# A twelve-sublayer decoder on one core: softmax exponentials moved behind the transposes, a second softmax and a head sum moved to TensorE

## The chip, the core and the metric

The kernel runs on one NeuronCore of one Trainium2 chip. The metric is device time in microseconds (us), the median of three runs. TensorE (PE) multiplies matrices into eight PSUM banks, VectorE (DVE), ScalarE (ACT) and GpSimd (POOL) work elementwise, and SyncE (SP) issues the loads and stores. Each engine runs its own instructions in the order in which the program wrote them; engines wait for each other by semaphores.

## The reference

Eight sequences of 128 tokens with 128 features pass through four layers of three sublayers each. After each sublayer comes `x = layernorm(x + sublayer(x))`, without gain or bias. The context has 77 tokens a sequence. The sublayers, by the names that the kernel uses:

- l0a: linear attention of test-time-training form, on a LayerNorm of x; l0x: cross-attention with 16 heads of 8 and a mask on the context; l0f: 8 experts of width 512 with GELU, the best two by a gate.
- l1a: gated linear attention; l1x: cross-attention whose temperature comes from a small GELU network on statistics of the scores; l1f: 8 experts with ReLU.
- l2a: causal self-attention with rotary positions; l2x: cross-attention with two softmaxes; l2f: 8 heads of 64 whose values and outputs mix five experts.
- l3a: self-attention with batch statistics over all eight sequences; l3x: cross-attention; l3f: a linear map on 6-bit quantised values.

What l2x computes matters most here:

```
attn  = softmax(q @ k.T * SCALE)                 # per head, over the 77 context tokens
gate  = 0.5 * mean(g) + 0.5 * max(g)             # one number a sequence and head
attn2 = softmax(gate * attn)
attn  = w * attn2 + (1 - w) * attn
out   = (attn @ v) @ w_proj + b_proj
```

and of l2f the last line, in which five experts' outputs are summed over the heads that chose them:

```
out = einsum('bthe,bthk,ekd->btd', mask_o, attn, Wo)
```

## The kernel before

**Two streams.** The batch is cut into two streams of four sequences (`GROUP`). Both run the same stages; stream 0 leads, and each stream has four PSUM banks, `bank(0)` to `bank(3)`. For each stage and engine a generator (`l0x_pe`, `l0x_act`, ...) yields after every few instructions. `TURNS` is a string of 0s and 1s for each engine: the engine takes the next piece of stream 0 or of stream 1, as the string says. So the order on an engine is fixed when the program is written, and a piece that waits holds up both streams' later pieces on that engine. l3a needs batch statistics of both streams, so the program has two parts, and the second has its own strings.

**A cross-attention stage.** A stage has 8 units; a unit is 8 of the 16 heads of one sequence. For each unit PE makes the scores (`scores`, L464) into banks 0 and 1, DVE subtracts each row's maximum (`shift`, L481 and L482), ACT takes the exponential in place (`attend_act`, L580, 616 columns), and PE turns the unit, four heads at a time, into bank 2 (`turn_half`, L494). ACT copies each half to `PT` (`keep_half`, L502), and PE multiplies it with the values (L521) and, for the sums, with a constant table (L527) into bank 3 (`values`). After two units ACT makes the reciprocals of the sums as exp(-ln) (`keep_rec`, L537 and L538), and DVE scales (`normalise`, L544). `attend_pe`, `attend_act` and `attend_dve` run this in half steps. l0x, l1x, l2a and l3x use it.

**l2x before.** After the first exponential DVE sums the rows, makes `scale1` (gate over sum), forms the second softmax's argument (L1751), takes its maximum (L1752), and ACT runs 8 exponentials of 77 columns with accumulated sums (L1702). DVE scales the result (L1761), POOL scales the first softmax (L1785) and adds the two (L1792), and only then PE turns the mixture. The values need no sums there.

**l2f before.** For each of four sequences POOL multiplies the heads' outputs with four experts' shares (L2118), ACT does the fifth (L1983), DVE sums over the 8 heads (L2067 for four experts, L2069 for the fifth), PE turns the sums (L1913), ACT keeps them, and PE applies the output weights.

**LayerNorm.** `sum_stats` and `norm_apply` on DVE (L399, L401, L414) with `norm_rstd` on ACT between (L407, L408); `norm_apply` signals `x_ready` once, after its four blocks, and `turn_x` (L423) on PE turns the four blocks.

**Tables.** ACT needs another set of function tables for GELU than for exp and ln. l0f and l1x load the sets by hand around each group of GELUs; where an instruction of the other stream stands in between and wants the other set, a load is put in before it:

```
act.preload_act_table_set("gelu_and_others")          # L1003
for t in range(TILES):
    ...
act.preload_act_table_set("natural_log_exp_and_others")  # L1012
```

**Loads.** SP issues them all at the start (`load_all`): x, all constants, the first weights, rows, context, mask, three small weight tables, then the large weights in four cuts. l0a waits for whole tables, and DVE first makes five casts (`once_dve`).

Of the kernel before, what the change touches and what calls it, by code (L numbers as in the profile page):

```python
# [32 lines left out]
def columns(pieces):  # L33

    at, n = {}, 0
    for name, width in pieces:
# [21 lines left out]
W128_CUTS = ["l0f_w1", "l0f_w2", "l1a_wq", "l2a_wq"]  # L58
# [9 lines left out]
CON, CON_N = columns([("ident", 128), ("row0", 128), ("hm16", 16), ("hq4", 4), ("hm4", 4), ("low", 128), ("up", 128),  # L68
                      ("sup", 128), ("incl", 128), ("causal", 128), ("scan", 512), ("tie8", 64), ("tie5", 25), ("pick", 128),
# [3 lines left out]
def constants():  # L73
# [3 lines left out]
    def put(name, a):  # L77
# [77 lines left out]
            "0100000100000000000000000000000001010101000011110101010101010101010101010101010101010101101111111111"  # L155
            "0111000111101111110101110010000000010010010000100001000100010110111111110110001100000110000001010101"
            "0101001101010100101001000101110010011110010111010101111011000010100101010101011001110101111010001100"
            "1110000010111111111001101001001000011000000110010101010011001010100100000000010001000100000101011101"
            "1100111011111101110011101010001011000011110011111111010101010101010101010101010000001011110010101111"
            "0101010101111100111101110110010111100001111001000000111110000110100010000000111000001111000000000011"  # L160
            "11000111100001111111000011111111000001011101111111111111001"),
        (
            "001100101011000010111001000010010010010001110101010101001101010101011000110110111111101")),
    "act": (
        (
            "0101001000000000000100001101010101010101011101111101100110111000000100001000101000000000010011011110"
            "1111011000100000100110010011001001111001001100100101100101111001101011110101100000100000011101011000"
            "1101101101001110000000001001001011101011111100101000010011000010000100010001100000110111010110110110"
            "0101011000010010010010111011101111011111110111011111110101001100110101111110000110011010100010001000"
            "0100101011101100111111110111101000101001100110011010000100010110000100010001011010111000010000000001"  # L170
            "1001010001111001101011110100101011110000100000100111111111111111111100001001"),
        (
            "001011010010011010001000100001010101101001011001101010010101011011110111101")),
    "dve": (
        (
            "0101000000000000000001101100110101010101010101001001011101111011011101111010100000101010101011001010"
            "0101100111011011000010000001000000100010010010000001010100000010110111001110101101010100101000111101"
            "1101010111010111111100001011011011010011011000010010101100111100110010111001111111010101010110010000"
            "0110001100010000110001100001100101011010011001001110000001010101010101000111010101010100101010001101"
            "11010101010101010111001"),  # L180
        (
            "000111001011001100101010001010101010110101001101")),
    "pool": (
        (
            "0101001100000111110000000001111111110000011111000000000000000011111000001111100001100000001100110001"
# [2412 lines left out]
```

## Time and profile before

| what | us |
|---|---|
| median of three runs (960.57 to 963.5) | 961.12 |
| the profiled execution | 965.51 |
| its span, first to last instruction | 963.7 |
| PE busy in the span (76%) | 734.6 |
| DVE busy (65%) | 629.7 |
| ACT busy (56%) | 539.0 |
| POOL busy (20%) | 194.2 |

Stages end, by the last of the four multiplies of `norm_apply`, about here: stream 0's l0a at 67 us, l0x 121, l0f 229, l1a 287, l1x 399, l1f 450, l2a 539, l2x 649, l2f 793, l3a 872, l3x 924, l3f 944; stream 1's, in the same order, at 86, 184, 318, 374, 468, 520, 605, 749, 845, 876, 942 and 961 us.

A profile is one execution. The busy time of an engine is the time in which at least one of its instructions ran. The granted clock (PEclk) is the share of PE's full 2.4 GHz that it was given; it has two levels, 0.5 (1.2 GHz) and 1.0, and a stretch's figure is a mean over time.

### The profile page before, as it was taken

Reading aid. Unit: us, or ns where it says so; the run is one execution under the profiler, and the core shown is the slowest. Engines: PE = TensorE matmul, PEld = TensorE weight load, DVE = VectorE, ACT = ScalarE, POOL = GpSimd, SP = SyncE. Lnnn points to the kernel's source line nnn. Section 1 sums busy time; section 2 is a strip of 40 time slices with the busy share of each in tenths; the row PEclk is TensorE's granted clock in tenths of the full one; section 3 lists DMA queues with packets and bytes.
Section 4 is the critical chain, followed back from the end, with each engine's and each line's share of the span. In section 5 each row is a group of like instructions: output and inputs, shape, how many; then the busy total and the mean of one; then the engine's idle time right before and its main releaser. Section 6 shows DMA issues by size and latency. Waiting matters only on the chain.

```text
span 963.7 us, 15033 instructions
## 1 busy us (share of the span) xinstructions
PE 734.6 (76%) x5704; PEld 508.6 (53%) x5715; DVE 629.7 (65%) x1319; ACT 539.0 (56%) x1181; POOL 194.2 (20%) x180
## 2 busy tenths in 40 slices
PE   0999999889797688699898866677557846568951
PEld 0797656556574276357465434343336534445741
DVE  3456443312445954965756786889998999847676
ACT  1355488866795655576454466555655545335730
POOL 6002000000201011000101112434645454503000
PEclk9999799999798758699999977657567767579975
DMA  8300000000000000000000000000000000000000
GB/s 338 164 2 2 1 1 1 1 1 1 1 1 1 0 1 2 1 1 2 1 1 2 1 1 2 0 1 1 0 1 1 1 1 0 1 0 1 2 1 22
DMA packets 2071, 13.55 MB, mean 14 GB/s; under 512 B 248, under 2 KB 400, under 8 KB 1488
## 3 DMA queue, kind: packets, MB, share of 16 engines
q1 hardware_dynamic: 2000, 12.59, 3.3%
q8 instruction: 46, 0.75, 0.3%
q14 instruction: 25, 0.20, 0.1%
HBM read 12.06 MB, written 0.52 MB: 13 GB/s over the span
## 4 chain that ended last, share of the span: by engine, by line
PE 47%; DVE 30%; ACT 12%; issue 8%; DMA 1%; POOL 1%; SPq 0%; DVEq 0%; ACTq 0%; POOLq 0%
PE PS L494 7%; PE PS L464 4%; PE PS L521 4%; PE PS L987 4%; PE PS L973 3%; DVE mx L481 3%; PE PS L527 3%; DVE SP L2091 2%; DVE X L414 2%; ACT L1003 1%; ACT L1012 1%; DVE E L482 1%; PE PS L1486 1%; PE PS L698 1%; PE PS L1499 1%
## 5 line engine op out<-in xcount | busy, mean ns | idle before, releaser
L502 ACT ACTIVATE PT<-PS 77x512 f32<-77x512 f32 (+1 forms) x160 | 93.1, 587 | 82.2 <-PE PS L494 81.7
L494 PE MATMUL PS<-con,E 128*77 128x128 f32 (+1 forms) x608 | 107.7, 309 | 36.1 <-POOL E L1792 22.2
L494 PEld LDWEIGHTS PS<-con,E 128*77 128x77 f32 (+1 forms) x608 | 77.5, 163 | 80.1 <-issue 32.6
L481 DVE TENSOR_REDUCE mx<-PS 128x8 f32<-128x616 f32 (+1 forms) x80 | 70.4, 879 | 45.7 <-PE PS L469 15.2
L447 POOL TENSOR_TENSOR SP<-KT,con 128x308 f32<-128x308 f32 (+1 forms) x40 | 30.4, 791 | 328.5 <-ACT KT L622 179.3
L464 PE MATMUL PS<-SP,QT 32*128 32x308 f32 (+1 forms) x320 | 76.5, 568 | 21.7 <-DVE w L482 13.0
L521 PE MATMUL PS<-PT,VS 77*32 77x128 f32 (+1 forms) x1280 | 72.5, 316 | 10.2 <-DVE ONT L544 7.8
L973 PE MATMUL PS<-XT,w 128*128 128x512 f32 x128 | 66.5, 629 | 12.7 <-ACT E L1009 6.5
L952 DVE SCALAR_TENSOR_TENSOR Y<-PS,SP,Y 128x128 f32<-128x128 f32 x128 | 36.0, 345 | 48.4 <-PE PS L987 36.0
L580 ACT ACTIVATE E<-E 128x616 f32<-128x616 f32 (+1 forms) x64 | 50.7, 793 | 18.0 <-DVE E L482 16.7
L482 DVE TENSOR_TENSOR E<-PS,mx 128x616 f32<-128x616 f32 (+1 forms) x60 | 54.8, 913 | 2.1
L527 PE MATMUL PS<-PT,con 77*32 77x128 f32 (+1 forms) x1024 | 55.4, 291 | 0.0
L521 PEld LDWEIGHTS PS<-PT,VS 77*32 77x32 f32 (+1 forms) x1280 | 36.3, 122 | 31.1 <-issue 20.8
L1287 POOL TENSOR_TENSOR PT<-QT,con 128x256 f32<-128x256 f32 x16 | 10.9, 704 | 193.2 <-DVE QT L1228 189.0
L464 PEld LDWEIGHTS PS<-SP,QT 32*128 32x128 f32 x320 | 27.8, 207 | 41.5 <-issue 37.5
L414 DVE TENSOR_SCALAR X<-Y,mv,rstd 128x128 f32<-128x128 f32 x96 | 30.5, 383 | 12.9 <-ACT rstd L408 12.8
L973 PEld LDWEIGHTS PS<-XT,w 128*128 128x128 f32 x128 | 21.7, 194 | 32.4 <-ACT E L1009 11.9
L544 DVE TENSOR_TENSOR ONT<-PS,REC 128x128 f32<-128x128 f32 x32 | 9.2, 286 | 39.1 <-ACT REC L538 39.1
L407 ACT ACTIVATE rstd<-mv,eps_col 128x4 f32<-128x4 f32 x26 | 7.7, 295 | 47.9 <-DVE mv L401 47.8
L527 PEld LDWEIGHTS PS<-PT,con 77*32 77x32 f32 (+1 forms) x1024 | 33.2, 118 | 0.5
L2091 DVE TENSOR_TENSOR SP<-SP,VS 128x512 f32<-128x512 f32 x32 | 30.8, 964 | 1.0
L987 PEld LDWEIGHTS PS<-w,E 128*128 128x128 f32 x256 | 29.6, 192 | 2.4 <-issue 2.1
(407 smaller groups left out, 1793.4 us busy)
## 6 DMA issues: line engine op xcount, KB each, us to landing
w<-w_in SPq DMA_DIRECT2D x2, 2048.0 KB, 15.9
w<-w_in SPq DMA_DIRECT2D x1, 2325.5 KB, 23.2
w<-w_in SPq DMA_DIRECT2D x1, 2003.5 KB, 27.5
con<-con_in SPq DMA_DIRECT2D x1, 1016.5 KB, 6.9
row<-row_in SPq DMA_DIRECT2D x1, 777.0 KB, 8.9
X<-x_in SPq DMA_DIRECT2D x2, 256.0 KB, 3.2
out<-X SPq DMA_DIRECT2D x2, 256.0 KB, 2.0
w<-w_in SPq DMA_DIRECT2D x1, 406.0 KB, 7.5
```

The source lines that it names most:

```text
L414: m = nc.vector.tensor_scalar(dst[:, g], src[:, g], mv[:, g, 0:1], rstd[:, g:g + 1], ALU.subtract, ALU.mult)
L464: m = nc.tensor.matmul(b, QT[rows, g * 128:(g + 1) * 128], spread(g, K)[rows], start=True, stop=low is None and full is None)
L481: dve_link(nc.vector.tensor_reduce(m, s, AX.X, ALU.max))
L482: nc.vector.tensor_tensor(dst.rearrange("p (b h k) -> p b h k", b=2, h=4), s, bc(m, 3, K), ALU.subtract).then_inc(sem("shifted"), 1)
L494: t = nc.tensor.transpose(bank(2)[0:K, j * 128:(j + 1) * 128], src[:, h * K:(h + 1) * K], ident)
L502: nc.scalar.activation(PT[0:K, m % 2, 512 * half:512 * half + 512], bank(2)[0:K], ACT.Copy).then_inc(sem("probs_kept"), 1)
L521: t = nc.tensor.matmul(bank(3)[32 * col:32 * col + 32, 0:128], VS[0:K, g, 32 * (half * HALF + h):32 * (half * HALF + h) + 32], PT[0:K, m % ...
L527: t = nc.tensor.matmul(bank(3)[32 * col:32 * col + 32, 128:256], c("pick", 32 * (2 * half + s), 32)[0:K], PT[0:K, m % 2, h * 128:(h + 1) * ...
L580: nc.scalar.activation(unit_E(u, K), unit_E(u, K), ACT.Exp, scale=scale).then_inc(sem("exps"), 1)
L973: nc.tensor.matmul(bank(n % 2), w("l0f_w1", e * 512 + t * 128, 128), XT[:, :], start=True, stop=True).then_inc(sem("l0f_up"), 1)
L987: m = nc.tensor.matmul(bank(2 + e % 2)[:, g * 128:(g + 1) * 128], hidden((e * TILES + t) % 8)[:, g * 128:(g + 1) * 128], w("l0f_w2", e * 5 ...
L2091: nc.vector.tensor_tensor(wide_v[:, g], wide_v[:, g], v_parts[:, e], ALU.add).then_inc(sem("l2f_v"), 1)
```

## The change

- Loads are reordered and cut: x (a semaphore for each stream), the part of the constants, weights and rows that l0a uses, then the rest. The five casts move from the start of DVE's program into l0a (`make_casts`, at the first level step of stream 0).
- `use_exp` and `use_gelu` remember which table set was loaded last and load only on a change. They stand before each ACT instruction that needs a set.
- `norm_apply` signals after each of its four blocks, and `turn_x` waits for each block.
- In l0x, l1x, l2a and l3x the separate exponential goes. PE turns the shifted scores, and `keep_half` takes the exponential while it moves them from PSUM.
- In l2x the first exponentials are turned and copied as they are. POOL lowers them by their least value (or their greatest possible value, by the gate's sign) and scales them; PE turns that too, into the same bank 2, and ACT's keep takes the second exponential. PE multiplies both with the values and makes both sums; the two softmaxes are mixed at the outputs, 128x128 a sequence.
- In l2f PE adds the eight heads' parts by accumulating matmuls with the identity, which also turns them; DVE's sums go, and the stage has two half steps less.
- All eight `TURNS` strings are new, apart from POOL's last.

The core of the diff:

```
+FIRST_LOADS, REST_LOADS = 6 * 16, 5 * 16
+W128_CUTS = ["l0x_wq", "l0f_w1", "l0f_w2", "l1a_wq", "l2a_wq"]
...
+        def use_table(act, name):
+            if loaded["set"] != name:
+                act.preload_act_table_set(name)
+                loaded["set"] = name
...
             def norm_apply(dve, n, src, dst):
                 dve.wait_ge(*at("norm_rstd", n + 1))
                 for g in range(GROUP):
-                    m = nc.vector.tensor_scalar(dst[:, g], src[:, g], mv[:, g, 0:1], rstd[:, g:g + 1],
-                                                ALU.subtract, ALU.mult)
-                m.then_inc(sem("x_ready"), 1)
-                yield
+                    nc.vector.tensor_scalar(dst[:, g], src[:, g], mv[:, g, 0:1], rstd[:, g:g + 1],
+                                            ALU.subtract, ALU.mult).then_inc(sem("x_ready"), 1)
+                    yield
...
-            def keep_half(act, m, half, K):
+            def keep_half(act, m, half, K, scale):
+
+                use_exp(act)
                 act.wait_ge(*at("probs_turned", 2 * m + half + 1))
...
                 nc.scalar.activation(PT[0:K, m % 2, 512 * half:512 * half + 512], bank(2)[0:K],
-                                     ACT.Copy).then_inc(sem("probs_kept"), 1)
+                                     ACT.Exp, scale=scale).then_inc(sem("probs_kept"), 1)
...
             def attend_act(act, h, a, done, K, scale):
                 u = h // 2
-                if h % 2 and u < UNITS:
-                    act.wait_ge(*at("l1x_scaled", u + 1) if a == 1 else at("shifted", a * UNITS + u + 1))
-                    nc.scalar.activation(unit_E(u, K), unit_E(u, K), ACT.Exp, scale=scale).then_inc(sem("exps"), 1)
-                    yield
```

The second softmax of l2x: on POOL, on ACT and on PE (`l2x_values` runs its loop over the two turned tables, with values and sums of each).

```
+                    pool.wait_ge(*at("l2x_scaled", u + 1))
+                    if u >= 2:
+                        pool.wait_ge(*at("l2x_turned2", 2 * (u - 2) + 2))
+                    nc.gpsimd.tensor_tensor(d, e1, bc(of_unit(least1, u), 2, CTX),
+                                            ALU.subtract).then_inc(sem("l2x_lowered"), 1)
+                    yield
+                    pool.wait_ge(*at("l2x_lowered", u + 1))
+                    nc.gpsimd.tensor_tensor(d, d, bc(of_unit(scale1, u), 2, CTX),
+                                            ALU.mult).then_inc(sem("l2x_weighted"), 1)
...
+                        nc.scalar.activation(l2x_PT2(d)[0:CTX, 512 * half:512 * half + 512], bank(2)[0:CTX], ACT.Exp
+                                             ).then_inc(sem("l2x_kept2"), 1)
...
+                for n, probs_of in enumerate((PT[0:CTX, m % 2], l2x_PT2(u)[0:CTX])):
+                    for s in range(2):
+                        first, last = half == 0 and s == 0 and n == 0, half == 1 and s == 1
+                        for col in range(4):
+                            h = 4 * s + col
+                            pe_rows = slice(32 * col, 32 * col + 32)
+                            nc.tensor.matmul(bank(3)[pe_rows, 256 * n:256 * n + 128],
+                                             VS[0:CTX, g, 32 * (half * HALF + h):32 * (half * HALF + h) + 32],
+                                             probs_of[:, h * 128:(h + 1) * 128], start=first, stop=last,
+                                             skip_group_check=True)
```

The head sums of l2f on PE, and what DVE no longer does:

```
+                        for b in range(2):
+                            for n in range(WH):
+                                m = nc.tensor.matmul(bank(g % 2)[:, 128 * b:128 * b + 128],
+                                                     o_parts[g % 2][:, b, n], ident,
+                                                     start=n == 0, stop=n == WH - 1)
+                        pe.wait_ge(*at("l2f_expert4", GROUP + g + 1))
+                        for n in range(WH):
+                            m = nc.tensor.matmul(bank(g % 2)[0:64, 256:384], o_part4[g % 2][:, n], ident,
+                                                 start=n == 0, stop=n == WH - 1)
...
-                        dve_link(nc.vector.tensor_reduce(a[:, 0:4], o_parts[g % 2].rearrange("p e h d -> p e d h"),
-                                                         AX.X, ALU.add), wait=False)
-                        nc.vector.tensor_reduce(a[:, 4], o_part4[g % 2].rearrange("p h d -> p d h"), AX.X,
-                                                ALU.add).then_inc(sem("l2f_summed"), 1)
```

## Rows read from the trace of the kernel before

**Rows 1.** Busy time by stretch: start:end, length, PE, PEld, DVE, ACT, POOL, clock, DMA share, GB/s.
```profile
0.00:24.00 24.00, 1.56 (x7) 1.28 (x8) 7.82 (x29) 2.73 (x6) 14.63 (x14) 1.00 0.89 337
24.00:121.00 97.00, 95.04 (x903) 75.16 (x903) 51.45 (x141) 48.21 (x109) 7.81 (x10) 0.93 0.10 42
121.00:318.00 197.00, 170.84 (x1096) 117.85 (x1090) 76.89 (x213) 151.28 (x193) 9.62 (x13) 0.95 0.00 1
318.00:540.00 222.00, 187.06 (x1508) 120.90 (x1516) 148.94 (x324) 123.73 (x222) 20.17 (x23) 0.86 0.00 1
540.00:845.00 305.00, 202.94 (x1333) 136.13 (x1336) 267.16 (x430) 166.17 (x556) 132.30 (x108) 0.69 0.00 1
...
871.00:923.00 52.00, 47.99 (x672) 34.75 (x672) 34.31 (x74) 33.93 (x70) 7.46 (x10) 1.00 0.01 2
```

**Rows 2.** Shares by line of the chain of waits, 121:318 and 540:845 us.
```profile
by line: PE PS L987 18.3%; PE PS L973 15.5%; issue 10.4%; ACT L1003 6.8%; ACT L1012 6.8%; ACT E L1009 3.7%; ACT PT L1009 3.7%; ACT L1009 2.6%; PE PS L1119 2.6%; DVE mx L481 1.9%; PE PS L464 1.9%; DVE w L482 1.6%; PE PS L494 1.6%; ACT L407 1
...
by line: issue 11.5%; PE PS L494 6.2%; DVE SP L2091 6.1%; PE PS L521 3.7%; DVE small L2067 3.4%; PE PS L464 3.3%; DVE mx L481 3.2%; DVE small L1752 2.6%; DVE w L2067 2.4%; DVE small L1744 2.3%; DVE E L482 2.3%; DVE PT L326 2.2%; DVE X L414 
```

**Rows 3.** Timeline of the start: start us, duration, engine, line, operation, [idle before <-releaser].
```profile
15.43 2.24 DVE L2474 CAST ident_bf<-con 128x128 bf16<-128x128 f32 x1 [15.43 <-DMA w<-w_in]
...
22.44 2.11 PE L423 MATMUL PS<-con,E 128*128 128x128 f32 x8 [22.44 <-DVE E L414]
```

**Rows 4.** Timeline of ACT: the first and last table load, and one pair's second.
```profile
0.73 1.28 ACT L2488 ACT_TABLE_LOAD   x1 [0.73 <-PEq L2591]
...
142.06 1.28 ACT L1003 ACT_TABLE_LOAD   x1
143.36 1.26 ACT L1009 ACTIVATE E<-PS,w 128x512 f32<-128x512 f32 x2
...
428.07 1.28 ACT L1381 ACT_TABLE_LOAD   x1
```

**Rows 5.** Groups of ACT's instructions, whole span: xcount | busy us, mean ns | idle before.
```profile
L502 ACT ACTIVATE PT<-PS 77x512 f32<-77x512 f32 (+1 forms) x160 | 93.1, 587 | 82.2 <-PE PS L494 81.7
L580 ACT ACTIVATE E<-E 128x616 f32<-128x616 f32 (+1 forms) x64 | 50.7, 793 | 18.0 <-DVE E L482 16.7 <-DVE E L1443 1.1
L1702 ACT ACTIVATE SP<-SP,small 128x77 f32<-128x77 f32 x64 | 22.0, 346 | 11.5 <-DVE small L1753 11.5
```

**Rows 6.** Groups of DVE's instructions, 540:845 us.
```profile
L2067 DVE TENSOR_REDUCE small<-VS 128x256 f32<-128x2048 f32 x4 | 14.7, 3680 | 0.0
L1761 DVE TENSOR_TENSOR SP<-SP,small 128x616 f32<-128x616 f32 x8 | 6.4, 800 | 0.3
L1752 DVE TENSOR_REDUCE small<-w 128x8 f32<-128x616 f32 x8 | 6.4, 795 | 0.3
L2069 DVE TENSOR_REDUCE small<-w 128x64 f32<-128x512 f32 x4 | 4.0, 1003 | 0.0
```

**Rows 7.** Timeline of PE; granted clock 1.00 at 215 and 370, 0.50 at 360 us.
```profile
215.86 3.73 PE L987 MATMUL PS<-w,E 128*128 128x128 f32 x32
...
360.60 1.11 PE L494 MATMUL PS<-con,E 128*77 128x128 f32 x4 [0.77 <-ACT PT L502]
361.64 0.66 PE L521 MATMUL PS<-PT,VS 77*32 77x128 f32 x8
362.06 0.66 PE L527 MATMUL PS<-PT,con 77*32 77x128 f32 x8
...
366.18 3.56 PE L1137 MATMUL PS<-w,E 128*128 128x128 f32 x16 [0.69 <-ACT E L1198]
369.58 0.60 PE L494 MATMUL PS<-con,E 128*77 128x128 f32 x4
370.11 0.42 PE L521 MATMUL PS<-PT,VS 77*32 77x128 f32 x8
370.35 0.40 PE L527 MATMUL PS<-PT,con 77*32 77x128 f32 x8
```

**Rows 8.** Timeline of POOL in l2f's last stage: four products of one sequence.
```profile
817.00 4.11 POOL L2118 TENSOR_TENSOR w<-KT,w 128x512 f32<-128x512 f32 x4
```

More of the change, by code:

```diff
@@ L1687, in l2x_act @@
                 if 0 <= h < L2X_HALVES:
-                    u = h // 2
-                    if h % 2 and u < UNITS:
-                        act.wait_ge(*at("shifted", 3 * UNITS + u + 1))
-                        nc.scalar.activation(l2x_E1(u), l2x_E1(u), ACT.Exp, scale=SCALE).then_inc(sem("exps"), 1)
-                        yield
-                    t = (h - 6) // 2
-                    if 0 <= t < UNITS and h < L2X_HALVES - 1:
-                        yield from keep_half(act, 3 * UNITS + t, h % 2, CTX)
@@ L1696, in l2x_act @@
-                    u = (h - 3) // 2
-                    if h % 2 and 0 <= u < UNITS:
-                        act.wait_ge(*at("l2x_max2", u + 1))
-                        e2 = heads(l2x_E2(u))
-                        for n in range(HALF):
-                            j = u * HALF + n
-                            m = nc.scalar.activation(e2[:, n], e2[:, n], ACT.Exp, bias=mx2[:, j:j + 1],
-                                                     accum_out=share2[:, j:j + 1])
-                        m.then_inc(sem("l2x_exps2"), 1)
+                    v, half = h // 2, h % 2
@@ new lines, in l2x_act @@
+                    if half and v < UNITS:
+                        use_exp(act)
+                        act.wait_ge(*at("shifted", 3 * UNITS + v + 1))
+                        nc.scalar.activation(l2x_E1(v), l2x_E1(v), ACT.Exp, scale=SCALE).then_inc(sem("exps"), 1)
+                        yield
+                    if 0 <= d < UNITS:
+                        use_exp(act)
+                        act.wait_ge(*at("l2x_turned2", 2 * d + half + 1))
+                        if d == 0 and half == 0 and k == 1:
+                            act.wait_ge(*other("l1f_down", EXPERTS))
+                        if d >= 2 and half == 0:
+                            act.wait_ge(*at("values_done", 3 * UNITS + d - 1))
+                        nc.scalar.activation(l2x_PT2(d)[0:CTX, 512 * half:512 * half + 512], bank(2)[0:CTX], ACT.Exp
+                                             ).then_inc(sem("l2x_kept2"), 1)
+                        yield
@@ new lines, in l2x_act @@
+                    g = (v - 5) // 2
+                    if half == 0 and v >= 5 and v % 2:
+                        use_exp(act)
+                        act.wait_ge(*at("values_done", 3 * UNITS + 2 * g + 2))
+                        if g >= 1:
+                            act.wait_ge(*at("out_kept", 3 * GROUP + g))
+                        sums = bank(3).rearrange("p (n s q) -> p n s q", n=2, s=2)[:, :, 1]
+                        act_link(nc.scalar.activation(REC2, sums, ACT.Ln))
+                        nc.scalar.activation(REC2, REC2, ACT.Exp, scale=-1.0).then_inc(sem("l2x_rec"), 1)
```

360 lines of the change are left out of this document (197 added, 163 removed), and 11 rows, old and new, of the table STAGE_SIGNALS.

## The prediction

> **What bounds the kernel now.** I read the busy time by stretches first. PE is nearly full early (95 of 97 us, 171 of 197), DVE is nearly full late (267 of 305 us), and between them no engine is [rows 1]. The stretches are cut where a stage ends, at the last LayerNorm multiply (L414) of each; from 540 to 845 us the two streams run their l2x and l2f stages.
>
> Then the chain of waits, by stretch [rows 2]. In 121 to 318 us it is PE's l0f matmuls (L987, L973) with ACT's table loads between them: L1003 and L1012 hold 6.8% each, 27 us. In 540 to 845 us DVE's lines lead (L2091, L2067, L481, L1752), with POOL and short runs of PE between them. PE's mean granted clock is 0.95 in the one stretch and 0.69 in the other [rows 1].
>
> The start stands by itself: the first DVE operation waits until 15.4 us for a small weight load queued behind all the constants, and PE's first transpose comes at 22.4 us [rows 3].
>
> **The change part by part.** The sum is made against the profiled execution, 965.5 us with a span of 963.7 us. It stands 4.4 us over the median of the three timed runs, 961.1 us; as that is 0.5% and no stage is known to hold it, I take the gains off the median.
>
> *Ordered loads.* X comes first, each stream with a semaphore of its own, then six loads that l0a needs: con's first 512 columns (256 KB), 258 weight columns (132 KB), the three small weight tables and 128 row columns. With X that is 1.2 MB, against some 3.4 MB that stood ahead before. At 337 GB/s [rows 1] it is 3.6 us; with an estimated 4 us for issue and landing PE's first transpose starts near 9 to 10 us instead of 22.4. From 24 us on PE is full, so all of it counts, unless DVE's five casts, now inside l0a and behind the rest of the loads, hold l0a's levels up. That rest lands near 15 us, where DVE waits today [rows 3]; behind the casts on DVE stand both streams' l0a levels, for which PE waits. Bounds 6 and 14; I take **12**.
>
> *Tracked tables.* Now 67 loads of 1.28 us run, the first at 0.73 and the last at 428 us [rows 4]. 16 pairs come from the preloads at L1003 and L1012, the rest are put in where the streams alternate. The new code loads only when the wanted set differs from the last. Walking through the new ACT order I count 26 switches, all in l0f to l1x, and one load at the start: 40 fewer, 51 us of ACT. In 121 to 318 us PE is idle 26 us of 197 [rows 1]; that is the most that can come back there. About 23 loads stay in it, and the keep behind the transposes, a copy that any set could do, now wants the exponential's set. Bounds 0 and 26; a little over half of that stretch's loads go, so **12**.
>
> The Trainium skill (ScalarE: Activation LUTs, What ACT_TABLE_LOAD costs) gives 2.66 us for each switch, 1.28 of load and 1.38 of drain. The trace shows the load's 1.28 and the next ACTIVATE 0.02 us behind it [rows 4], so no drain of its own; by the page 40 loads would be an estimated 106 us of ACT, by the rows 51.
>
> *Exponentials as kept.* In l0x, l1x, l2a and l3x the separate Exp (L580, 64 of 0.79 us) goes, 50.7 us of ACT, and the copy behind the transposes (L502, 0.587 us) becomes the Exp [rows 5]. An Exp of 77x512 from PSUM is not in the trace; between that copy and L580's mean I take 0.59, the same shape. PE's transposes then wait for DVE's `shifted` instead of ACT's `exps`, one hop less a unit. Where PE is full (24 to 121 us, and l3x in 871 to 923, 48 of 52 us [rows 1]) it is worth 1 to 2 us. In 318 to 540 us PE is idle 35 us; with five fewer table loads around l1x's gelus I take **8** there, bounds 0 and 20.
>
> *LayerNorm in four steps.* Each block's multiply releases its own transpose. That hides three of four transposes (0.60 us for four at full clock, 1.11 at half [rows 7]) beside DVE, 0.4 to 0.8 us a turn, and only the 12 turns of the later stream can stand on the chain. With l3x's 1 to 2 us: **4**, bounds 0 and 10.
>
> *l2x and l2f, 540 to 845 us.* DVE loses in 16 units the two 616-wide products (L1751, L1761) and the maximum (L1752), 0.80 us each [rows 6]: 39 us. It loses l2f's head sums, 8 of 3.68 and 8 of 1.0 us [rows 6]: 37 us. It gains 16 minima, priced as L1752, 13 us; of the small operations some go and some come, and I leave them out. 267 us become 204.
>
> ACT loses 128 short Exps, 0.34 us apart (L1702) [rows 5], 44 us, and gains 32 keeps at 0.59 and 8 pairs of reciprocal steps, bounded by the same 0.59: some 28. POOL keeps two 616-wide operations a unit. In the new POOL order stream 1's units come ahead of most of stream 0's l2f, which frees the stream that ends last.
>
> PE pays for it. A unit of l2x gets 8 more transposes, 1.2 us at full clock and 2.2 at half, and 24 more value and sum matmuls: 48 instructions, which follow each other 8 per 0.24 us at full and 8 per 0.42 at half, 1.4 and 2.5 us. A group of l2f gets 24 accumulating 128-wide matmuls: 48 instructions at 0.117 (32 in 3.73, full) or 0.22 (16 in 3.56, half), 5.6 or 10.7 us, less three old transposes, 0.45 or 0.8 [rows 7]. Over 16 units and 8 groups: 42 + 41 = 83 us at full, 75 + 79 = 154 at half. PE's 203 us at mean clock 0.69 are 140 us of full-clock work; with 83 it is 223, so PE becomes the longest engine here. In the stretches where it already is, its mean clock was 0.93, 0.95, 0.86 and 1.00 [rows 1]. I take 0.92, 242 us of PE, and 90% filled (DVE fills 88% today): 269 us instead of 305, **36** gained. Ends: 233 us if DVE still sets the pace (204 at 88%), 359 if the clock stays 0.69.
>
> Waits added there: bank 2 now serves two transposed tables in turn, so PE and ACT alternate four times a unit. A round is 0.60 (PE) and 0.59 (ACT) with 0.18 between (PE's 0.77 idle behind a keep of 0.59) [rows 7], 5.5 us a unit, at half clock 7.5: 60 us for a stage's 8 units, and two streams have their own banks, so 305 us are cover enough. DVE's shift also waits for POOL's product of four units back; behind it on DVE stand the other stream's l2f operations. I cost it at nothing while POOL is under four units late; without that cover it costs one POOL operation a unit.
>
> Sum: 12 + 12 + 8 + 4 + 36 = 72; 961 - 72 = **889 us**.
>
> **The rivals.**
> *PE stays at half clock (slower).* In l2x and l2f PE does what it does now and 83 us more, in short bursts between ACT's keeps. If the granted clock stays at 0.69, the stretch takes 359 us, 54 more; with the other terms (36) the kernel takes 961 + 54 - 36 = 979 us. It decides from the clock at which PE fills today's 305 us: 223/(0.9 x 305) = 0.81. For it: 0.69 is today's clock there. Against: l3x of both streams, the same scores, transposes and values, ran 52 us at 1.00 [rows 1].
>
> The Trainium skill (TensorE: Matmul & The Clock Gate, Part 4: PE-mode transpose) holds that transposes do not bring the full clock, which speaks for this rival. The row of l3x, whose units have their 8 transposes like the others, does not agree.
>
> *The sums become l2f's tail.* The last stream's four groups are paced by POOL's four products, 4.11 us a group [rows 8]. If PE runs the sums at half clock, 10.7 us each, the tail grows by 4 x 6.6 = 26 us: 915 us. For it: late in l2f PE has little else. Against: 5.6 us at full clock would nearly hide.
>
> *The early stretches give nothing.* PE covers exponentials and tables, or loads are still put in at every alternation: 20 us less, 909 us. For it: PE at 171 of 197 us. Against: 27 us of L1003 and L1012 on the chain.
>
> *PE is no bound at all.* DVE's 204 us set the stretch, 233 us, 72 gained: 961 - 36 - 72 = 853 us. For it: DVE leads that chain today. Against: 223 us of PE do not fit 233 without gaps.
>
> **How the numbers follow.** Forecast 889 us, 0.45; the tail 0.18; nothing early 0.14; PE no bound 0.12; PE at half clock 0.09; 0.02 for sums that cancel. The range 845 to 940 takes in both middle rivals together (935) and the fast one; about 0.06 lie below and 0.12 above. Faster by over 0.3%, which is what a measurement can tell here (the three runs spread so much): 0.88. Same 0.03, slower 0.09.
>
> **What would show it.** PE's first transpose near 9 us. 27 table loads. No separate Exp before the transposes. No 2048-element reduction on DVE; DVE near 204 us in l2x and l2f, PE above 230, the stretch near 270 us. The granted clock there above 0.85; below 0.81 the forecast fails, and a first transpose later than 16 us takes its first term.

## The result, and the profile after

The changed kernel takes 932.1 us (median of 4 runs, 927.6 to 939.9) against 962.3 us for the kernel before in the same series: a ratio of 0.9683, 95% interval 0.9600 to 0.9765. Timed twice more on other chips it stood at 0.9606 and 0.9550. So it is faster, as forecast, but by some 30 us where 72 were forecast. (Ratios, and the times of e6 and e10 below, leave out runs that were disturbed, so a ratio need not be the quotient of two medians.) The profiled execution has a span of 928.2 us, 35.5 less than before.

In all blocks of rows, three dots stand for rows that are left out. Busy time by stretch, cut where the stages end as in [rows 1]: start:end, length, PE, PEld, DVE, ACT, POOL, granted clock, DMA share, GB/s.

```profile
0.00:11.00 11.00, 1.46 (x7) 1.47 (x8) 4.65 (x24) 2.54 (x6) 6.96 (x10) 1.00 0.73 229
11.00:100.00 89.00, 86.16 (x860) 69.16 (x859) 51.82 (x144) 40.16 (x94) 15.59 (x15) 1.00 0.27 109
100.00:268.00 168.00, 162.29 (x1111) 115.90 (x1110) 64.54 (x191) 98.75 (x145) 5.87 (x10) 0.99 0.00 1
268.00:515.00 247.00, 210.64 (x1626) 135.90 (x1625) 165.36 (x349) 109.90 (x207) 23.32 (x27) 0.80 0.00 1
515.00:764.00 249.00, 211.33 (x2246) 158.81 (x2242) 184.04 (x326) 121.86 (x292) 109.74 (x94) 0.86 0.01 1
764.00:807.00 43.00, 37.94 (x266) 32.05 (x266) 10.48 (x25) 14.56 (x44) 16.98 (x15) 0.90 0.00 1
835.00:887.00 52.00, 49.62 (x708) 35.30 (x706) 32.28 (x64) 24.68 (x52) 7.48 (x10) 1.00 0.01 2
```

The stretch of l2x and l2f, 540 to 845 us before, is 515 to 807 now (the fifth and sixth row): 292 us for 305. In it DVE fell from 267 to 195 us, PE rose from 203 to 249, the clock from 0.69 to 0.87. The engine that fills the stretch most has changed; its length fell by 13 us where 36 were forecast.

The chain of waits of that stretch says it by line (shares; [rows 2] has DVE's lines there):

```profile
by line: PE PS L1984 10.7%; PE PS L509 6.5%; PE PS L1685 5.9%; PE PS L1989 5.2%; PE PS L1692 5.1%; PE PS L1738 4.9%; issue 4.1%; PE PS L1965 3.7%; PE PS L479 3.5%; ACT PT L1759 2.5%; ACT w L1774 2.4%; DVE X L430 2.4%; PE PS L1945 2.2%; PE P
```

L1984 and L1989, the new sums over l2f's heads, lead with 16%; L1685 and L1692 are l2x's values and sums, L509 and L1738 its two turns.

The start answers [rows 3]: the first transpose, then the first of DVE's casts.

```profile
9.54 1.97 PE L438 MATMUL PS<-con,E 128*128 128x128 f32 x8 [9.54 <-DMA row<-row_in]
...
18.44 1.55 DVE L2471 CAST ident_bf<-con 128x128 bf16<-128x128 f32 x1
```

ACT's table loads answer [rows 4]: the first, two around a LayerNorm in l0f, the last.

```profile
0.73 1.28 ACT L302 ACT_TABLE_LOAD   x1 [0.73 <-PEq L2668]
...
153.40 1.28 ACT L302 ACT_TABLE_LOAD   x1
154.70 0.30 ACT L423 ACTIVATE rstd<-mv,eps_col 128x4 f32<-128x4 f32 x1
155.03 0.21 ACT L424 ACTIVATE rstd<-rstd 128x4 f32<-128x4 f32 x1
155.25 1.28 ACT L302 ACT_TABLE_LOAD   x1
...
373.70 1.28 ACT L302 ACT_TABLE_LOAD   x1
```

ACT's groups over the span answer [rows 5]; the keeps of L519 are now the exponentials, at 0.592 us for the copy's 0.587, and L580's 50.7 us are gone.

```profile
L519 ACT ACTIVATE PT<-PS 77x512 f32<-77x512 f32 (+1 forms) x128 | 75.2, 592 | 109.2 <-PE PS L509 109.1
L302 ACT ACT_TABLE_LOAD x27 | 34.6, 1283 | 1.2 <-PEq L2668 0.7
```

PE's groups of l2f's sums in 515 to 807 us, 48 us together, and PE's timeline in the end of that stretch with DVE's next instruction:

```profile
L1984 PE MATMUL PS<-con,VS 128*128 128x128 f32 x128 | 17.1, 298 | 1.8 <-POOL VS L2184 1.8
L1989 PE MATMUL PS<-con,w 128*64 128x128 f32 x128 | 15.7, 276 | 0.0
L1984 PE MATMUL PS<-con,w 128*128 128x128 f32 x128 | 15.1, 276 | 0.0
```

```profile
770.51 3.88 PE L1984 MATMUL PS<-con,VS 128*128 128x128 f32 x32
774.32 1.96 PE L1989 MATMUL PS<-con,w 128*64 128x128 f32 x16
...
795.76 3.84 PE L1984 MATMUL PS<-con,w 128*128 128x128 f32 x32
799.53 1.96 PE L1989 MATMUL PS<-con,w 128*64 128x128 f32 x16
...
803.28 0.69 DVE L408 TENSOR_TENSOR Y<-PS,X 128x512 f32<-128x512 f32 x1 [30.71 <-PE PS L2000]
```

Four groups of 5.8 us (3.88 + 1.96), the first and the last of which are shown, stand behind one another on PE, with l2f's other matmuls between them, while DVE, which did these sums before, waits 30.7 us. PE is busy for 38 of these 43 us.

A table of stage ends helps from here on: the start of the last LayerNorm aggregate behind a stage, in us of each trace. s0 and s1 are the two streams; the names on the right are experiments told below.

```
                 before   after   e12    a2     e2b    e20
s0's l2a ends     535.3   511.5  489.4  514.4  514.4  517.0
s1's l2a ends     603.3   553.0  557.1  555.9  555.9  557.2
s1's l2f ends     843.0   805.1  800.4  797.5  775.1  763.6
the last one      959.2   923.7  915.7  916.0  902.4  887.9
```

From before to after, stream 0 is 24 us earlier at the end of l2a and stream 1 is 50; at the end of l2f 38 are left, at the very end 35.5. So what l2x and l2f gained depends on the cut: 14 us counted from stream 0's l2a (25 in a2's trace), and a loss of 12 (2 in a2's) counted from the l2a of stream 1, which ends last.

### The profile page after: what moved, and what is told of

It reads as the page before. It is cut to its first block, busy times and chain, and to the rows that moved or that the text cites. A ratio compares the mean times of both kernels' runs of the same rounds, so it can differ in the third digit from the quotient of the medians.

```text
span 928.2 us, 17202 instructions
## 1 busy us (share of the span) xinstructions
PE 787.5 (85%) x6971; PEld 569.7 (61%) x6971; DVE 558.7 (60%) x1241; ACT 425.3 (46%) x869; POOL 188.1 (20%) x180
## 4 chain that ended last, share of the span: by engine, by line
PE 70%; DVE 18%; ACT 6%; issue 3%; POOL 1%; DMA 1%; SPq 0%; DVEq 0%; ACTq 0%; POOLq 0%
PE PS L509 8%; PE PS L1001 6%; PE PS L987 6%; PE PS L479 5%; PE PS L538 4%; PE PS L1984 3%; PE PS L544 3%; DVE mx L496 2%; PE PS L1685 2%; PE PS L1498 2%; PE PS L1989 2%; PE PS L1692 2%; PE PS L1506 2%; PE PS L1738 2%; DVE X L430 2%
## 5 line engine op out<-in xcount | busy, mean ns | idle before, releaser
L519 ACT ACTIVATE PT<-PS 77x512 f32<-77x512 f32 (+1 forms) x128 | 75.2, 592 | 109.2 <-PE PS L509 109.1
L509 PE MATMUL PS<-con,E 128*77 128x128 f32 (+1 forms) x608 | 106.1, 304 | 11.2 <-ACT PT L519 4.8
L509 PEld LDWEIGHTS PS<-con,E 128*77 128x77 f32 (+1 forms) x608 | 75.3, 159 | 52.5 <-issue 36.3
L479 PE MATMUL PS<-SP,QT 32*128 32x308 f32 (+1 forms) x320 | 70.5, 533 | 17.5 <-DVE E L497 9.1
L987 PE MATMUL PS<-XT,w 128*128 128x512 f32 x128 | 62.7, 610 | 3.9 <-ACT PT L1023 2.4
L538 PE MATMUL PS<-PT,VS 77*32 77x128 f32 (+1 forms) x1024 | 56.3, 294 | 2.0 <-ACT PT L519 2.0
L430 DVE TENSOR_SCALAR X<-Y,mv,rstd 128x128 f32<-128x128 f32 x96 | 33.1, 403 | 12.2 <-ACT rstd L424 11.8
L538 PEld LDWEIGHTS PS<-PT,VS 77*32 77x32 f32 (+1 forms) x1024 | 26.9, 114 | 19.8 <-issue 12.0
L1759 ACT ACTIVATE PT<-PS 77x512 f32<-77x512 f32 x32 | 18.8, 591 | 32.5 <-PE PS L509 32.3
L1023 ACT ACTIVATE PT<-PS,w 128x512 f32<-128x512 f32 x32 | 21.8, 687 | 23.1 <-PE PS L987 22.5
```

Source lines behind the costliest of these rows:

```text
L430: nc.vector.tensor_scalar(dst[:, g], src[:, g], mv[:, g, 0:1], rstd[:, g:g + 1], ALU.subtract, ALU.mult).then_inc(sem("x_ready"), 1)
L479: m = nc.tensor.matmul(b, QT[rows, g * 128:(g + 1) * 128], spread(g, K)[rows], start=True, stop=low is None and full is None)
L509: t = nc.tensor.transpose(bank(2)[0:K, j * 128:(j + 1) * 128], src[:, h * K:(h + 1) * K], ident)
L519: nc.scalar.activation(PT[0:K, m % 2, 512 * half:512 * half + 512], bank(2)[0:K], ACT.Exp, scale=scale).then_inc(sem("probs_kept"), 1)
L538: t = nc.tensor.matmul(bank(3)[32 * col:32 * col + 32, 0:128], VS[0:K, g, 32 * (half * HALF + h):32 * (half * HALF + h) + 32], PT[0:K, m % ...
L987: nc.tensor.matmul(bank(n % 2), w("l0f_w1", e * 512 + t * 128, 128), XT[:, :], start=True, stop=True).then_inc(sem("l0f_up"), 1)
```

## The experiments

All ratios are to the kernel before on the same chip, with 95% intervals; diffs are against the changed kernel unless they say otherwise.

### The price of l2f's sums on PE

**e1**, one head of eight:

```diff
-                            for n in range(WH):
+                            for n in range(1):
                                 m = nc.tensor.matmul(bank(g % 2)[:, 128 * b:128 * b + 128],
...
-                                                     start=n == 0, stop=n == WH - 1)
+                                                     start=n == 0, stop=n == 0)
```

> The changed kernel with one of eight heads in each of l2f's sums on PE (24 matmuls a group become 3); left out: the other seven heads. In the profile after, these sums (L1984, L1989) are 48 us of PE's busy time in 515 to 807 us and 23 of it in the last 43 us, where DVE has nothing for 31 us. Theory A (PE's own work is the bound of l2x and l2f now, so the sums moved from DVE to PE stand in the line): 42 us of PE work go, the time falls by 28 to 42 us against the changed kernel, to 890 to 905. Rival B (the stretch is bound by the steps between the engines, turned, kept, weighted, and PE only waits in them): it falls by less than 12.

**e2**, all heads in bf16:

```diff
-            o_parts = [o.rearrange(...) for o in (flat_VS[:, 0:2048], room(0, 2048))]
+            o_parts = [o.bitcast(BF16).rearrange(...) for o in (flat_VS[:, 0:1024], room(0, 1024))]
...
-                                                     o_parts[g % 2][:, b, n], ident,
+                                                     o_parts[g % 2][:, b, n], ident_bf[:, :],
```

> The changed kernel with l2f's weighted parts written in bf16 by POOL and ACT and summed with a bf16 identity. A float32 matmul stands as two instructions in the trace (128 for 64 matmuls), so theory A has about half of 48 us of PE work go: 16 to 24 us faster than the changed kernel (908 to 916), and more by some us if POOL's products get quicker too. Rival B: within 5 us of the changed kernel.

Measured: e1 910.8 us (0.9331, 0.9234 to 0.9428), e2 911.5 us (0.9324, 0.9226 to 0.9421). The changed kernel did not run on their chip; its three ratios are 0.9550 to 0.9683, so both lie some 21 to 35 us under it. That is more than rival B allows and agrees with A, but for e1 it does not show A's 28. The two are equal: once bf16 has made the sums cheap, taking away more gains nothing. Side by side on one chip:

> The changed kernel again, as the measure for the next run of this call: 0.96 to 0.97 of the kernel before.

> The changed kernel with l2f's sums in bf16 once more, now beside the changed kernel on one chip. Theory A: 16 to 26 us faster than it, nearly all of it between the ends of the two streams' l2x and l2f. Rival (the other chip was kinder): under 8.

a2 925.4 us (0.9550, 0.9478 to 0.9623), e2b 907.5 us (0.9372, 0.9302 to 0.9441): 18 us, in the forecast band. The sums' groups in e2b, which were 48 us in the changed kernel, and the two kernels' stretches of l2f and of l3x:

```profile
L1990 PE MATMUL PS<-ident_bf,w 128*64 128x128 bf16 x64 | 5.9, 245 | 0.0
L1985 PE MATMUL PS<-ident_bf,VS 128*128 128x128 bf16 x64 | 5.9, 266 | 1.8 <-POOL VS L2185 1.8
L1985 PE MATMUL PS<-ident_bf,w 128*128 128x128 bf16 x64 | 4.9, 237 | 0.0
```

e2b:

```profile
677.00:746.00 69.00, 56.32 (x385) 45.68 (x385) 63.02 (x91) 39.84 (x117) 42.85 (x34) 0.78 0.00 1
746.00:775.00 29.00, 23.19 (x183) 16.90 (x181) 12.99 (x23) 14.81 (x45) 20.20 (x18) 0.88 0.00 1
...
806.00:865.00 59.00, 56.89 (x704) 39.20 (x702) 32.25 (x57) 24.80 (x52) 7.53 (x10) 0.84 0.01 2
```

a2:

```profile
677.00:752.00 75.00, 64.56 (x472) 53.73 (x471) 62.11 (x87) 39.60 (x116) 41.61 (x34) 0.91 0.00 1
752.00:797.00 45.00, 40.27 (x286) 34.02 (x286) 13.07 (x25) 15.34 (x46) 20.21 (x18) 0.92 0.00 1
...
827.00:879.00 52.00, 49.63 (x706) 35.23 (x706) 32.23 (x61) 24.72 (x52) 7.48 (x10) 1.00 0.01 2
```

The sums take 16.7 us for 48 (46 in a2); the last section shrinks from 45 to 29 us, where POOL's products (20 us) now weigh almost as much as PE's 23. Of the 22 us gained at l2f's end, 7 are given back in l3x, which is the same work at a clock of 0.84 instead of 1.00.

**e4 and e5**, the sums moved alone, both ways. e4 puts them on PE in the kernel before; e5 puts them back on DVE in the changed kernel, its eight turns set in where the parts come:

```diff
 e5
-                        for b in range(2):
-                            for n in range(WH):
-                                m = nc.tensor.matmul(bank(g % 2)[:, 128 * b:128 * b + 128], ...
+                        for b, n in ((0, 128), (1, 128), (2, 64)):
+                            m = nc.tensor.transpose(bank(g % 2)[0:n, 128 * b:128 * b + 128], ...
...
+                        nc.vector.tensor_reduce(a[:, 0:4], o_parts[g % 2].rearrange("p e h d -> p e d h"), ...
```

> The kernel before with l2f's sums on PE alone (the order of all else as before). Theory A: 42 us leave DVE, 42 to 48 us come to PE in the same stretch, so it is a trade: within 12 us of the kernel before, either side. Rival C (the prediction's account: DVE was the bound there, and only the other half, l2x, spoiled the gain): 15 to 30 us faster than before.

> The changed kernel with l2f's sums back on DVE and three transposes a group on PE, all else as changed. Theory A (a trade of one engine for the other): within 10 us of the changed kernel, and rather faster, since DVE is idle for 31 us at the end of l2f while PE sums. Rival C (the move of the sums is what gains): 15 to 30 us slower than the changed kernel.

e4: 1012.8 us (1.0347, 1.0222 to 1.0472), a loss of 2 to 5%. e5: 932.2 us (0.9544, 0.9459 to 0.9629), the same as the changed kernel within the intervals. So rival C falls: the move of the sums gains nothing that shows in the changed kernel, and loses in the old one, whose order was not made for it. Theory A is right in kind, yet its "within 12" misses e4.

### The early edits, undone and alone

The changed kernel as measure, then one edit taken back at a time:

> The changed kernel itself, as the measure for the three others of this call and, by its ratio to the kernel before, for those told earlier: both theories expect 0.96 to 0.977 of the kernel before, as measured.

**e6**, the table loads as before:

```diff
+                    act.preload_act_table_set("gelu_and_others")
                     for t in range(TILES):
...
-                        use_gelu(act)
...
                         yield
+                    act.preload_act_table_set("natural_log_exp_and_others")
```

> The changed kernel with the table loads where they were (a gelu load ahead of each of l0f's and l1x's blocks and an exp load behind it, not tracked). My prediction had 12 us for the tracked loads; the profile before has 67 loads of about 1.3 us, the one after 27. Theory A (the early edits give what was forecast): 8 to 16 us slower than the changed kernel. Rival D (the loads lay beside PE's work, which sets the time of l0f): under 4 us slower.

**e7**, the exponentials as a step of their own:

```diff
+                if h % 2 and u < UNITS:
+                    use_exp(act)
+                    act.wait_ge(*at("l1x_scaled", u + 1) if a == 1 else at("shifted", a * UNITS + u + 1))
+                    nc.scalar.activation(unit_E(u, K), unit_E(u, K), ACT.Exp, scale=scale).then_inc(sem("att_exps"), 1)
...
-                                     ACT.Exp, scale=scale).then_inc(sem("probs_kept"), 1)
+                                     ACT.Copy).then_inc(sem("probs_kept"), 1)
```

> The changed kernel with the exponentials of l0x, l1x, l2a and l3x as ACT's own step again (shifted, exponentials in place, turned, kept by a copy), on the changed kernel's order. My prediction had 8 us for their going. Theory A: 5 to 14 us slower. Rival D (ACT is at 46% of the span and only the length of a unit's chain changes, which the other stream hides): under 4 us slower.

**e8**, one release for a whole LayerNorm, and **e9**, the loads as before:

```diff
 e8
-                    pe.wait_ge(*at("x_ready", GROUP * n + g + 1))
+                    if g == 0:
+                        pe.wait_ge(*at("x_ready", GROUP * (n + 1)))
 e9
-            sp.dma_start(con[:, 0:first], con_in[:, 0:first]).then_inc(once("first_loaded"), 16)
+            sp.dma_start(con[:, :], con_in).then_inc(once("first_loaded"), 16)
...
-                    dve.wait_ge(sem("x_loaded"), 16)
+                    dve.wait_ge(once("x_loaded"), 32)
+                    dve.wait_ge(once("first_loaded"), FIRST_LOADS)
```

> The changed kernel with the transposes behind each LayerNorm waiting for all four groups again. The prediction's term for this split and l3x together: 4 us. Theory: 0 to 5 us slower than the changed kernel.

> The changed kernel with its loads in the old order and sizes, and its first sums behind both inputs, the constants and the rows again. The prediction's term: 12 us slower than the changed kernel (8 to 16), all of it before l0a's first transpose. Rival: under 4, if the later stages take the start back.

a1 930.4 us (0.9606, 0.9536 to 0.9676). e6 964.0 and 969.0 us in its two runs that count: some 36 more (the expectations of e10 and e12 below say 43). e7 955.8 us (0.9856, 0.9783 to 0.9929): 25 more. e9 935.8 us (0.9684, 0.9633 to 0.9735) and e8 941.4 us (0.9699, 0.9629 to 0.9769), of another series: some 0.8 and 0.9% of the kernel before, with intervals that overlap a1's, so neither is shown to be above nothing. The tables and the exponentials cost, undone, three times what the prediction gave them; e6's trace has the 67 loads of before, no more.

Now the other direction, on the order of before. **e10** has the tracked table loads, and DVE's five casts behind l0a's masks; its trace still has 31 loads, 36 fewer than before. **e12** has every edit but those to l2x and l2f, with the turns of before (where an instruction fell away its turn stays empty); in that order 41 loads are left.

```diff
 e12, against the changed kernel: l2x, l2f and TURNS of before, and
             def attend_act(act, h, a, done, K, scale):
                 u = h // 2
+                if h % 2 and u < UNITS:
+                    yield
```

> The kernel before, in its own order, with the tracked table loads alone (and DVE's five casts made after l0a's masks). The prediction's term: 12 us faster, 0.988 of the kernel before. The undone loads in the changed kernel cost 43 us; if that is their price in any order, 0.955 to 0.965. If the order decides (A3): 0.985 to 1.0.

> The kernel before, in its own order, with all edits of the change but those to l2x and l2f: ordered loads, tracked tables, exponentials as kept, LayerNorm handed on in four. My prediction had 12 + 12 + 8 + 4 = 36 us for them, which is as much as the whole change gave. Theory A1 (they give about 36 us and the two rewrites nothing): 0.955 to 0.968 of the kernel before, equal to the changed kernel. Theory A2 (they give more, as the undone tables, 43 us, and the undone exponentials, 25 us, suggest, and the rewrites take some back): under 0.95. Theory A3 (they give less on an order that was not made for them, and the undone ones cost so much for the same reason): 0.97 to 0.99.

e10: 944.4 and 949.0 us in its two runs that count (0.9785, 0.9736 to 0.9833), 16 to 26 us. By the load that is some 0.6 us (21 for 36 loads) where e6 has 0.9 (36 for 40): undone on an order that was made for it, the edit costs more than it brings on one that wasn't. e12: 924.6 us (0.9544, 0.9489 to 0.9600), 39 to 50 us, at the edge between A1 and A2. The early edits alone give at least what the whole change gives. The two rewrites with their new order bring nothing on top: the changed kernel's three ratios are 0.9683, 0.9606 and 0.9550.

### Why the rewrites bring nothing

**e3**, a quarter of l2x's 32-column sums:

```diff
-                        for col in range(4):
+                        for col in range(4 if half == s == 0 else 0):
...
-                                                 c("pick", 32 * (2 * half + s), 32)[0:CTX],
+                                                 c("ones", 0, 32)[0:CTX],
```

> The changed kernel with a quarter of l2x's 32-column sums on PE (L1692: 29.9 us busy in 515 to 807 us, of which 22 go); left out: the sums over three quarters of the heads. Theory A (PE is the bound of l2x too): 15 to 22 us faster than the changed kernel. Rival B (l2x is bound by the round of PE turning, ACT keeping and turning again through the one PSUM bank 2, where the profile after has PE idle before L509 and L1738 for 3 to 5 us each): less than 8 us faster.

e3: 922.4 us (0.9509, 0.9423 to 0.9595), 8 us under a1: at the edge of rival B. It does not settle the question: with 22 us of matmuls gone PE's busy time in l2x fell only from 106 to 99 us, as the granted clock in the later part of l2x was 0.71 for a1's 0.82. Where PE waits in a1's l2x, it is mostly for ACT's keeps in the round through bank 2 (waited for: total us, times, longest):

```profile
PE PS L1738 <- ACT PT L1759: 7.7, 12, 0.8
PE PS L509 <- ACT w L1774: 4.8, 9, 0.7
```

**e14**, idle transposes into e12's bank 2 ahead of the wait for POOL, and **e16**, e12 with the bf16 sums:

```diff
 e14, against e12
                         if h % 2 == 0:
+                            pe.wait_ge(*at("probs_kept", 2 * (3 * UNITS + t)))
+                            for _ in range(16):
+                                nc.tensor.transpose(bank(2)[:, 0:128], ident, ident)
                             pe.wait_ge(*at("l2x_mixed", t + 1))
```

> The kernel of the early edits (e12) with 16 idle transposes ahead of each wait for POOL's mixed weights in l2x (256 in all, some 38 us of PE at full clock, put where PE waits 33 us in all). If the half clock of l2x (0.65 in e12) sets its time: the granted clock rises above 0.8 there, PE's own work gets quicker, and it is 10 to 30 us faster than e12. If DVE sets it (175 busy of 209 us): the clock rises and the time stays within 5 us, or grows by the filler.

> The kernel of the early edits (e12) with l2f's sums on PE in bf16 and l2x as before. If the float32 price alone made the sums on PE a loss, this gains on e12: 8 to 20 us, as 42 us leave DVE, which is at 93 of 102 us in the last l2f there. If PE's half clock makes any sum on PE dear: within 5 us of e12, or slower.

e14 928.3 us (0.9585, 0.9499 to 0.9671), e16 931.1 us (0.9599, 0.9526 to 0.9672); neither is shown to differ from e12. By stretch, from s0's l2a to s1's l2x (first row) and from there to the end of l2f: e12,

```profile
489.00:698.00 209.00, 149.87 (x1034) 97.61 (x1036) 175.01 (x332) 115.62 (x415) 82.94 (x66) 0.65 0.00 1
698.00:800.00 102.00, 74.16 (x319) 55.97 (x318) 93.18 (x103) 45.94 (x137) 49.90 (x42) 0.62 0.00 1
```

e14,

```profile
498.00:706.00 208.00, 162.23 (x1306) 118.19 (x1304) 174.80 (x332) 115.97 (x415) 82.91 (x66) 0.82 0.00 1
706.00:809.00 103.00, 71.92 (x307) 53.71 (x305) 93.60 (x107) 46.00 (x138) 50.01 (x43) 0.62 0.00 1
```

e16.

```profile
498.00:709.00 211.00, 152.95 (x1041) 98.61 (x1039) 174.47 (x323) 115.63 (x415) 82.67 (x66) 0.64 0.00 1
709.00:807.00 98.00, 69.88 (x485) 53.94 (x483) 58.87 (x90) 45.32 (x137) 51.59 (x43) 0.79 0.00 1
```

The filler lifts the granted clock of l2x from 0.65 to 0.82 and the stretch stays 208 us, with DVE at 175 in both. The filler takes 41 of PE's 162 us, so PE's other work fell from 150 to 121 us, and its waits for POOL from 33 to 14: so the half clock did not set the time, unless the filler, on the same engine, took a gain back. Of the causes weighed, DVE is the one left, and its 84% fits it. In e16 DVE falls from 93 to 59 us in l2f, and l2f takes 98 us for 102, with no engine above 71%. So there the engines' sums are not the bound; that the steps of one stream (values kept, POOL's products, sums, turned, kept) follow each other in these turns is my reading, and other turns for this mix were not tried.

**e20 and e21**: e2 with l2x's values and sums in bf16 too, and then l2f's values.

```diff
 e20, against e2
-                return room(2 * HALF * CTX + HALF * 128 * (u % 2), HALF * 128)
+                return room(2 * HALF * CTX + HALF * 64 * (u % 2), HALF * 64).bitcast(BF16)
...
-                                             VS[0:CTX, g, 32 * (half * HALF + h):32 * (half * HALF + h) + 32],
+                                             VSB[0:CTX, g, 32 * (half * HALF + h):32 * (half * HALF + h) + 32],
```

> The kernel with l2f's sums in bf16 (e2, 0.932 to 0.937 of the kernel before), and now l2x's kept exponentials, values and 32-column picks in bf16 as well: 512 float32 matmuls a stream become one instruction each, about 30 of 60 us of PE's work. If PE's work is the bound in l2x: 20 to 30 us faster than e2, 0.905 to 0.917 of the kernel before. If the round of turns and keeps through one bank is: 4 to 12 us faster, 0.92 to 0.933.

> As the last, with l2f's kept probabilities and summed values in bf16 too, so that its 128 value matmuls (15.6 us in the changed kernel) are one instruction each: some 8 us of PE's work go. If PE still ends l2f: 4 to 8 us faster than the run before it; if DVE or POOL does by now: within 3 us.

e20 893.4 us (0.9276, 0.9227 to 0.9325), e21 891.4 us (0.9257, 0.9185 to 0.9328). The ends of l2x, from s1's l2a on, in a2 and in e20:

```profile
556.00:680.00 124.00, 104.12 (x1340) 76.79 (x1332) 89.86 (x179) 63.08 (x140) 54.00 (x45) 0.86 0.01 2
```

```profile
557.00:667.00 110.00, 84.45 (x859) 58.21 (x856) 95.87 (x182) 63.92 (x141) 57.17 (x47) 0.83 0.01 1
```

14 us of the stretch go, and DVE, at 96 of 110 us, is the longest. e20's ratio lies in the band named for the round of turns (0.92 to 0.933); the trace's 14 us lie between the two bands. So PE's work bound l2x in part; that DVE is the bound once it is less is read from DVE's share and was not tried. e21 is the fastest version measured; its gain on e20 is not shown.

## Why the prediction was wrong

*The direction and the engine were right.* PE became the fullest engine of l2x and l2f, the rival with the stuck half clock did not come (0.87, above the 0.81 from which it would decide), DVE came to 195 us for 204 forecast, PE to 249 busy for 242, the sums to 48 us for 45.

*The term that failed most is "l2x and l2f ... 36 gained": it gave 13 in the first trace.* The forecast stretch was 242 us of PE, 90% filled: 269. Measured: 249 us, 85% filled: 292. 249/0.9 is 277, so 8 of the 23 us missed are PE's longer busy time (the clock, 0.87 for 0.92), and 15 are filling. The filling was taken from DVE's 88% of before, and a wait that the change adds, the round through bank 2, was put at nothing ("305 us are cover enough"). PE's waits for ACT's keeps at the two turns, in 515 to 764 us:

```profile
PE PS L1738 <- ACT PT L1759: 7.6, 12, 0.8
PE PS L509 <- ACT w L1774: 5.3, 9, 0.7
```

These 13 us are the largest part of PE's 43 idle us; without them PE would be some 90% filled, as forecast. That the time would fall by as much was not tried. In a2's trace the stretch is 283 us, with 244 of PE at a clock of 0.90: the clock's part is nearly gone there, the missing filling stays (12 us), and so do the two waits (14.2). The last 43 us, where DVE idles, are no part of the missing filling: PE is busy for 88% of them. What they cost is the price of the sums: from a2 to e2b the sums get some 30 us cheaper, and 22 us go by l2f's end.

*Where the rest is missing.* The first trace gained 35.5 of 72 us. Cut at stream 0's l2a as in the forecast, 23 us are missing in l2x and l2f, 11 ahead of them (25 gained, from 540 to 515, for the 36 of the four early terms) and 2.5 behind.

*The rival "the sums become the tail" had the place and not the reason.* It wanted half clock, 26 us; the tail came at 0.90, because the price at full clock, 5.8 us a group, already passed POOL's 4.1 [rows 8]. I held that it "would nearly hide".

*The early terms were mis-sized one by one and hid each other.* Their sum was forecast at 36; e12 gives 39 to 50. Tables: 12 forecast, 16 to 26 in e10. Exponentials: 8 forecast, 25 when undone. Both bounds named (26 and 20) were broken when the edit was undone in the changed order (36 and 25). For the tables the traces say where: e6 is 26 us behind a1 at the end of stream 1's l0f (301.7 for 275.7) and 35 once the last load is past (469.1 for 434.1), as 10 of its 67 loads stand behind l0f, and 4 of a1's 27. The bound had counted PE's idle time up to 318 us alone. Why the exponentials broke theirs stays open.

*Loads: 12 forecast, 12.9 at the first transpose, and less behind it.* The 4 us for issue and landing had no row beside it; the transpose came at 9.54 us, in the range. At the end of stream 0's l0a (65.3 us before) 12 us are left in the changed kernel's first trace (53.2), 5 in a1 (60.1) and 7 in a2 (57.9). e9 against a1 has the first transpose 8.6 us later (18.8 for 10.2), l0a's end 5 (65.0 for 60.1) and stream 0's l2a within 1 (521.1 for 520.6), so "all of it counts" did not hold there. The caveat named for it, the casts waiting for the rest of the loads, did not come: in a1 they start right behind DVE's own work. What made them late in a1 is mostly one DVE instruction ahead of them, 3.38 us for 0.57 in the first trace, and PE waited for the level behind it; why it took so long is not shown.

```profile
17.49 3.38 DVE L770 TENSOR_SCALAR E<-E 128x512 f32<-128x512 f32 x1
...
21.98 0.68 DVE L782 TENSOR_TENSOR E<-PS,con 128x512 f32<-128x512 f32 x1
22.58 2.07 DVE L2471 CAST ident_bf<-con 128x128 bf16<-128x128 f32 x1
```

```profile
PE PS L710 <- DVE E L782: 3.1, 1, 3.1
```

The first trace:

```profile
16.15 0.57 DVE L770 TENSOR_SCALAR E<-E 128x512 f32<-128x512 f32 x1
```

*A cost not in the sum: the new order.* At the end of s0's l2a e12 is 46 us ahead of the kernel before and the changed kernel 24; at s1's both are some 46 to 50. So stream 0 reaches l2x 22 us later than in e12, and stream 1 is 4 us ahead of it (553.0 for 557.1); 24 there, 14 in the l2 stretch of the table (308 to 294) and 2 lost behind it make the 35.5 us. How much of the 22 is a loss, how much lies in the order itself, and how much in l2x sharing PE with the other stream's early stages, was not separated.

*Table loads.* Between a load and the next ACTIVATE the trace after again has 0.02 us (153.40 + 1.28 to 154.70), and ahead of the next load as little (155.03 + 0.21 to 155.25). The Trainium skill (ScalarE: Activation LUTs, What ACT_TABLE_LOAD costs) counts 1.38 us of drain to each switch; no such gap stands in these rows, and the measurement decides. e10's 16 to 26 us are less than the 46 us of the 36 loads that went, so even the load's own time came back only in part.

## What to carry to other kernels

Work moved from the engine that is full to one that is not can make that one the next bound, and then its price there decides: the same sums took 37 us of DVE [rows 6], 48 us of PE in float32 and 16.7 in bf16. A filling taken from another engine's stretch is not a filling: the waits that the change itself adds, here the turns through one bank, belong in the sum. And price an edit in the order that it will run in: a table load less was worth some 0.6 us in one order, and a load more cost 0.9 in another.

## What the runs showed of the hardware

- Two sums of eight 128x128 blocks through an identity took 3.84 us at a granted clock of 1.00 in float32, as 32 instructions (the row at 795.76 us). In bf16 all the sums took 16.7 us for 48, a third, where the count of instructions is a half (192 for 384).
- Added transposes brought the clock up: e14 differs from e12 by 256 idle ones and a wait ahead of them, and l2x went from 0.65 to 0.82. The Trainium skill (TensorE: Matmul & The Clock Gate, Part 4: PE-mode transpose) holds that they don't count for it; the row does not agree. The prediction's row of l3x could not tell, as scores and values run there too.
- A gain ahead of a stage can be taken back by the clock in it: l3x took 52 us at 1.00 in a2 and 59 at 0.84 in e2b, with the same instructions there. What in the stages ahead of it decides that is not shown.
- A higher granted clock was no gain by itself: the stretch of l2x was 209 us at 0.65 and 208 at 0.82.
